# A mixture-of-experts stage in 86 fixed blocks of 256 rows, its weights split two stages earlier

## What was changed

The expert stage is a new function. It has 86 blocks of 256 rows; from the counts of the routing stage it works out which expert each block belongs to and which entries of the table it takes. Blocks with even numbers go up through the list, those with odd numbers go down from its end, so that each of two weight buffers changes its expert seldom; the weights, in parts already, and the biases are fetched by indirect DMA, the weights only where a block's expert differs from that of two blocks before (the index is out of bounds otherwise). ScalarE reads each hidden bank twice, once whole and once as the high part, in place of a cast on VectorE. The parts are made ahead of time, in 32 pieces of 128 by 1024: 20 in the edges' stage, 12 at the end of the routing stage; they lie in DRAM in between. The cuts of the edges' stage are loaded and made for each group. The radial layers work on two groups of edges in one product with block-diagonal weights, and the routing stage's steps are at most 4 groups long.

```diff
+BT = 2
+BR = BT * P
+XMAX = -(-CAP // BR)
+STRIDE = XMAX * BR
+BLOCKS = (N - EXPERTS) // BR + EXPERTS
+SLOTS = STRIDE + BR // EXPERTS * BT
+PIECE = 1024
+W_ROW = 4 * PIECE
+GE_PIECES = 20
...
-SUPERS = (1, 1, 2, 4, 4, 4, 8, 8, 8)
+SUPERS = (1, 1, 2, 4, 4, 4, 4, 4, 4, 4, 4, 4)
...
+def split_views(d):
+    for rows, home in (("w1_rows", "XN"), ("w2_rows", "out")):
+        d[rows] = d[home].rearrange("n c -> (n c)")[0:EXPERTS * P * W_ROW].rearrange("(r x) -> r x", x=W_ROW)
+def piece(d, c):
+    e, half = c // 4, c % 2
+    name, rows = ("moe_w1", "w1_rows") if c % 4 < 2 else ("moe_w2", "w2_rows")
+    mine = d[rows][e * P:(e + 1) * P, :]
+    return (d[name][e, :, half * PIECE:(half + 1) * PIECE], mine[:, half * PIECE:(half + 1) * PIECE],
+            mine[:, (2 + half) * PIECE:(3 + half) * PIECE])
...
+                def seg_rows(n):
+                    if n >= 2:
+                        sp.wait_ge(cuts_made, n - 1)
+                    sp.dma_start(seg[n % 2][:, :], d["dst_seg"][:, n * P:(n + 1) * P]).then_inc(seg_in[n % 2], 16)
+                def whole_piece(c):
+                    if c >= 2:
+                        sp.wait_ge(parts_out[c % 2], 32 * (c // 2))
+                    sp.dma_start(whole[c % 2][:, :], piece(d, c)[0]).then_inc(whole_in[c % 2], 16)
+                def parts_of(c):
+                    sp.wait_ge(low_ready, c + 1)
+                    sp.dma_start(piece(d, c)[1], high[c % 2][:, :].bitcast(F32)).then_inc(parts_out[c % 2], 16)
+                    sp.dma_start(piece(d, c)[2], whole[c % 2][:, :]).then_inc(parts_out[c % 2], 16)
...
                 for n in range(EG):
+                    if n >= 2:
+                        parts_of(n - 2)
                     if n + 2 < EG:
                         rows(n + 2)
+                        seg_rows(n + 2)
                     sp.wait_ge(shifted, n + 1)
                     for k, e in ((0, 0), (1, P - 1)):
                         sp.dma_start(tops[k][n * G * HEADS:(n + 1) * G * HEADS].rearrange("(q o) -> q o", o=1), top[n % 2][:, e:e + 1]).then_inc(tops_out[n % 2], 16)
+                    whole_piece(n)
...
+                def cuts(n):
+                    t, made = seg[n % 2], cut[n % 2]
+                    dve.wait_ge(seg_in[n % 2], 16 * (n // 2 + 1))
+                    then(dve.tensor_tensor(made[:, 1:P], t[:, 1:P], t[:, 0:P - 1], ALU.not_equal))
+                    dve.tensor_scalar(made[:, 1:P], made[:, 1:P], -FAR, None, ALU.mult).then_inc(cuts_made, 1)
+                def low_part(c):
+                    dve.wait_ge(high_ready, c + 1)
+                    dve.tensor_tensor(whole[c % 2][:, :].bitcast(FR), whole[c % 2][:, :], high[c % 2][:, :].bitcast(F32), ALU.subtract).then_inc(low_ready, 1)
...
+                    if n < EG:
+                        cuts(n)
                     if 0 <= n - 1 < EG:
                         scans(n - 1)
                     if 0 <= n - 2 < EG:
                         normalise(n - 2)
+                    if 0 <= n - 3 < GE_PIECES:
+                        low_part(n - 3)
...
+                    if 0 <= n - 3 < GE_PIECES:
+                        c = n - 3
+                        act.wait_ge(whole_in[c % 2], 16 * (c // 2 + 1))
+                        act.activation(high[c % 2][:, :], whole[c % 2][:, :], ACT.Copy).then_inc(high_ready, 1)
...
-            return [(v, k) for v, k in (((u, 1),) if odd else ((u - 1, 2), (u, 0))) if 0 <= v < EG]
+            return divmod(n - 2, 4) if 0 <= n - 2 < 2 * EG else None
...
+                left = 4 * EXPERTS - GE_PIECES
+                def whole_piece(i):
+                    if i >= W:
+                        sp.wait_ge(parts_out[i % W], 32 * (i // W))
+                    sp.dma_start(whole[i % W][:, :], piece(d, GE_PIECES + i)[0]).then_inc(whole_in[i % W], 16)
                 for u in range(EG - 6, EG):
                     if u + 4 < EG:
                         radial_in(u + 4)
                     radial_out(u)
+                    if u >= EG - W:
+                        whole_piece(u - EG + W)
+                for i in range(left):
+                    sp.wait_ge(low_ready, i + 1)
+                    sp.dma_start(piece(d, GE_PIECES + i)[1], high[i % W][:, :].bitcast(F32)).then_inc(parts_out[i % W], 16)
+                    sp.dma_start(piece(d, GE_PIECES + i)[2], whole[i % W][:, :]).then_inc(parts_out[i % W], 16)
+                    if 1 <= i and i - 1 + W < left:
+                        whole_piece(i - 1 + W)
...
+                    if q == SG - 1:
+                        dve.tensor_copy(s.counts[:, :], run[:, SG, :])
...
+                def radial_layer(v, k):
+                    w, src = ((m1[:, :], rbf[v % 2]), (m2[:, :], r1), (m3[:, 0, :], r2), (m3[:, 1, :], r2))[k]
+                    at = 4 * v + k
+                    if v == 0:
                         pe.wait_ge(m_in, 48)
                     if k == 0:
-                        pe.wait_ge(rbf_in[u % 2], 16 * (u // 2 + 1))
-                    if at > 1:
-                        pe.wait_ge(radial_empty, at - 1)
-                    pe.matmul(radial[0:P if k == 2 else H1, :], w[:, :], src[:, :], start=True, stop=True).then_inc(radial_full, 1)
+                        pe.wait_ge(rbf_in[v % 2], 32 * (v // 2 + 1))
+                    emptied = at if k in (1, 2) else at - 1
+                    if emptied > 0:
+                        pe.wait_ge(radial_empty, emptied)
+                    pe.matmul(radial[k % 2][:, :], w, src[:, :], start=True, stop=True).then_inc(radial_full, 1)
...
+def stage_experts(nc, d, s, psum):
...
+    R, RT, RING, LAG, NB = 6, 8, 4, 2, 4
+    HC = HID // P
+    FR = mybir.dt.float32r
+    K = BLOCKS
...
+            @block.gpsimd
+            def _(pool):
...
+                def gather(k):
+                    if k >= R:
+                        pool.wait_ge(scattered[k % R], 16 * BT * (k // R))
+                    pool.wait_ge(tab_in[k % RT], 16 * (k // RT + 1))
...
+                def scatter(k):
+                    pool.wait_ge(y_ready, k + 1)
...
+                def biases_of(k):
+                    if k >= NB:
+                        pool.wait_ge(biased, k - NB + 1)
...
+                def first_weights(k):
+                    if k >= 2:
+                        pool.wait_ge(hidden_used, (k - 1) * HC)
+                    pool.indirect_dma_start(
+                        out=w1[k % 2][:, :], out_offset=None, in_=d["w1_rows"].bitcast(FR),
+                        in_offset=bass.IndirectOffsetOnAxis(ap=weights[:, k:k + 1], axis=0),
+                        bounds_check=EXPERTS * P - 1, oob_is_err=False).then_inc(w1_in[k % 2], 16)
...
+                for k in range(K + LAG):
+                    if k + 1 < K:
+                        first_weights(k + 1)
+                    if k >= LAG:
+                        scatter(k - LAG)
+                    if k + 3 < K:
+                        gather(k + 3)
+                    if k + 5 < K:
+                        entries_of(k + 5)
+                    if k + 2 < K:
+                        biases_of(k + 2)
+                    if k + 1 < K:
+                        second_weights(k + 1)
...
+            @block.scalar
+            def _(act):
+                def turned_rows(k):
+                    act.wait_ge(turned, k + 1)
+                    act.activation(x_raw[:, :, :], x_bank, ACT.Copy)
+                    act.activation(x[0][:, :, :], x_bank, ACT.Copy).then_inc(x_ready, 1)
+                def deviation(k):
+                    act.wait_ge(stats_ready, k + 1)
+                    act.activation(sd[:, k % 2, :], mv[:, k % 2, :, 1], ACT.Sqrt, bias=s.eps[:, 0:1]).then_inc(sd_ready, 1)
+                def result_out(k, j):
+                    act.wait_ge(result_full, BT * k + j + 1)
+                    if k >= 2 and j == 0:
+                        act.wait_ge(y_ready, k - 1)
+                    act.activation(y[k % 2][:, j, :], result[(BT * k + j) % 3][:, 0:C], ACT.Copy, scale=chance(k, j)).then_inc(result_used, 1)
+                def hidden_out(k, f):
+                    i = k * HC + f
+                    act.wait_ge(hidden_full, i + 1)
+                    if i >= RING:
+                        act.wait_ge(h_split, i - RING + 1)
+                    bank = hidden[i % 4][:, 0:BR]
+                    act.activation(h_raw[:, i % RING, :], bank, ACT.Relu, bias=b1_of(k, f))
+                    act.activation(h[0][:, f, :], bank, ACT.Relu, bias=b1_of(k, f)).then_inc(hidden_used, 1)
+                deviation(0)
+                for k in range(K):
+                    turned_rows(k)
+                    if k:
+                        result_out(k - 1, 0)
+                    if k + 1 < K:
+                        deviation(k + 1)
+                    if k:
+                        result_out(k - 1, 1)
+                    act.wait_ge(biases_in[k % NB], 16 * (k // NB + 1))
+                    for f in range(HC):
+                        hidden_out(k, f)
+                for j in range(BT):
```

(157 more changed lines are left out.)

193 lines of the change are left out of this document (156 added, 37 removed).

## The computation

```python
# inside _L0_ffn_ref: T = 20000, D = 256, E = 8
logits = x @ gate_w + gate_b
probs = jax.nn.softmax(logits, axis=-1)
idx = jnp.argmax(probs, axis=-1)
prb = jnp.take_along_axis(probs, idx[:, None], axis=1)[:, 0]
pos = (jnp.cumsum(one_hot, axis=0) * one_hot).sum(-1).astype(jnp.int32) - 1
kept = pos < C                       # C = ceil(1.25 * T / E) = 3125
buf = jnp.zeros((E, C, D), dtype=h.dtype).at[idx, pos_safe].set(x, mode='drop')
hmid = jax.nn.relu(jnp.einsum('ecd,edf->ecf', buf, w1) + b1[:, None, :])   # 256 to 1024
ybuf = jnp.einsum('ecf,efd->ecd', hmid, w2) + b2[:, None, :]               # 1024 to 256
y_tok = ybuf[idx, pos_g] * (prb * kept)[:, None]
# inside _L1_gnn_ref, over the edges; its first three layers are worked out early
r = jax.nn.silu(edge_rbf @ M1)       # 16 to 64
r = jax.nn.silu(r @ M2)
r = jax.nn.silu(r @ M3)
```

## Baseline

| what | us |
|---|---|
| median time | 3315.3 |
| the profiled execution: time, span | 3313.12, 3311.0 |
| PE busy, of the span | 2828.2 (85%) |
| DVE busy | 2349.1 (71%) |
| ACT busy | 1685.7 (51%) |
| POOL busy | 1373.0 (41%) |
| first and last high-by-low product of the second expert layer start at | 676.2, 1866.8 |

### One profiled run, no edit

One profiled execution on the slowest core, in us unless ns is written; L12 is line 12 of the kernel. 1 busy time (PEld: TensorE's weight loads), 2 busy tenths in 40 slices (PEclk: granted clock), 3 DMA queues, 4 the chain that ended last, 5 costly groups with the idle time before them and its releaser, 6 DMA issues. The chain is left out here.

```text
span 3311.0 us, 55017 instructions
## 1 busy us (share of the span) xinstructions
PE 2828.2 (85%) x19056; PEld 2528.2 (76%) x19056; DVE 2349.1 (71%) x5767; ACT 1685.7 (51%) x3514; POOL 1373.0 (41%) x1290
## 2 busy tenths in 40 slices
PE   7874797099999999999999588885989915999997
PEld 5763332099999999999999566664779915999997
DVE  6864564278888888888888567775977767555654
ACT  4752665145444444445454277765977710444443
POOL 7777267623343334333433345521111101555552
PEclk9986898599999999999999899997999958999999
DMA  7842674301221212121210133314756610111110
GB/s 248 239 101 90 185 207 130 102 30 47 66 81 54 75 52 77 60 84 59 78 38 21 41 100 101 110 59 130 237 183 229 228 57 12 37 46 46 43 44 30
DMA packets 146920, 319.30 MB, mean 96 GB/s; under 512 B 66972, under 2 KB 71694, under 8 KB 144000
## 3 DMA queue, kind: packets, MB, share of 16 engines
q1 hardware_dynamic: 80736, 150.44, 15.1%
q0 software_dynamic: 65280, 144.12, 13.5%
q10 hardware_dynamic: 624, 21.18, 1.9%
HBM read 228.61 MB, written 131.81 MB: 109 GB/s over the span
## 5 line engine op out<-in xcount | busy, mean ns | idle before, releaser
L1336 PE MATMUL bank<-moe_w_high,moe_h_high 128*128 128x256 f32 x1600 | 465.2, 291 | 14.1 <-DVE moe_h_low L1302 12.1
L1337 PE MATMUL bank<-moe_w_low,moe_h_high 128*128 128x256 f32 x1600 | 453.1, 283 | 0.0
L1338 PE MATMUL bank<-moe_w_high,moe_h_low 128*128 128x256 f32 x1600 | 453.0, 283 | 0.0
L1118 POOL DMA_INDIRECT scratch_X<-moe_rows,moe_tab x200 | 220.4, 1102 | 559.9 <-DVE moe_rows L1265 511.1
L1187 ACT ACTIVATE moe_h_raw<-bank,moe_b 128x320 f32<-128x320 f32 x640 | 334.9, 527 | 221.6 <-PE bank L1338 216.8
L1336 PE MATMUL bank<-moe_x_high,moe_w_high 128*128 128x320 f32 x1280 | 396.6, 310 | 2.4 <-DVE moe_x_low L1288 2.4
L1337 PE MATMUL bank<-moe_x_low,moe_w_high 128*128 128x320 f32 x1280 | 396.3, 310 | 0.0
L1338 PE MATMUL bank<-moe_x_high,moe_w_low 128*128 128x320 f32 x1280 | 396.2, 310 | 0.0
L1108 POOL DMA_INDIRECT moe_rows<-scratch_X,moe_tab x200 | 252.1, 1260 | 221.5 <-DMA moe_tab<-scratch_moe_table 159.6
L1336 PEld LDWEIGHTS bank<-moe_w_high,moe_h_high 128*128 128x128 f32 x1600 | 306.7, 192 | 20.0 <-DVE moe_h_low L1302 16.3
L1337 PEld LDWEIGHTS bank<-moe_w_low,moe_h_high 128*128 128x128 f32 x1600 | 307.2, 192 | 0.0
(11 more groups left out here) (388 smaller groups left out, 7798.8 us busy)
## 6 DMA issues: line engine op xcount, KB each, us to landing
rt_rows<-scratch_X SPq DMA_DIRECT2D x40, 512.0 KB, 6.9
scratch_D<-moe_zeros SPq DMA_DIRECT2D x40, 512.0 KB
ns_rows<-scratch_X SPq DMA_DIRECT2D x40, 512.0 KB
ns_dd<-scratch_D POOLq DMA_DIRECT2D x40, 512.0 KB, 5.1
nu_rows<-scratch_X SPq DMA_DIRECT2D x40, 512.0 KB, 3.6
out<-nu_base POOLq DMA_DIRECT2D x40, 512.0 KB
moe_w_raw<-in_moe_w SPq DMA_DIRECT2D x16, 1024.0 KB
rt_comp<-in_sh_row SPq DMA_DIRECT2D x80, 128.0 KB
```

What stands on the lines that cost most here:

```text
L1118: pool.indirect_dma_start(out=DST, out_offset=bass.IndirectOffsetOnAxis(ap=entry(i, k, j, 0), axis=0), in_=rows[r][:, j, :], in_offset=Non ...
L1336: pe.matmul(out, a[0][sa], b[0][sb], start=start, stop=False)
L1337: pe.matmul(out, a[0][sa], b[1][sb], start=False, stop=False)
L1338: return pe.matmul(out, a[1][sa], b[0][sb], start=False, stop=stop)
```

## On the chip

Change in run time: -4.7%.

The changed kernel takes 3165.79 us (median of 4 runs, 3160.74 to 3170.77) against 3315.88 us before: ratio 0.9533, 95% interval 0.9509 to 0.9557, faster by 150 us. The profiled execution has a span of 3159.0 us, 152 us less than before.

A forecast was written before the change was run, and what follows sets the result against it. The prediction took TensorE to bound the expert stage; its terms, -168 + 22 + 15 + 45 - 15 - 10 = -111 us against 3315.88 us before, gave 3205 us, range 3130 to 3300.

The forecast's parts named there:

- 12.0 us for a block of 256 rows: Expert stage: 11.0 us for 96 products of 256 columns plus 1.0 us for four transposes; 86 blocks take 1032 us.
- The shorter last block: End of the expert stage: the last block, now shorter, gives 10 us.
- 22 us for hand-offs: Expert stage: stalls of 0.25 us a block were allowed for, +22 us.
- 15 us for changes of expert: Expert stage: six later changes of expert, whose 4 MB of stored parts come between blocks, +15 us.
- the 0.474 us assumed for them: Expert stage: each of ScalarE's 16 readings a block takes at most 0.474 us; ScalarE needs 9.7 us against 12.0.
- Forecast +45 us: Edges' stage: each of 20 rounds pays 2.2 us for subtraction, cut, ScalarE copy, 1.5 MB traffic and queued cuts.
- -15 us for a third fewer radial steps: Routing stage: TensorE is busy 47.6 of 50 us, so fewer radial steps give back about 15 us.
- the tail unchanged: Routing stage's end: last table writes halve, but 12 pieces, 18 MB, take about 80 us at 219 GB/s; no net change.
- -168: Expert stage: computing 22,016 rows instead of 25,600 removes 168 us, from 1200 us to 1032 us.

## Afterwards

### Why the prediction held, and where its terms missed

**The cause of the gain is the number of rows, at TensorE's pace.** The forecast took the expert stage to be bound by TensorE, scaled its cost by product columns and came to 12.0 us for a block of 256 rows, 1032 us for 86. The new stage takes 1033.5 us, 12.0 us a block, and TensorE is busy 300.00 of 300 us in its middle. With the block count set to 100, so that 25,600 rows are computed as before, the kernel took 3331.94 us and the stage 1200.6 us: 14 blocks cost 167.1 us, for which the forecast had 168; the stage was then 17.0 us shorter than the old one, and the whole kernel 16 us slower than before. Of the 184.1 us that the stage lost, 167 come from computing 22,016 rows instead of 25,600. The other 17.0 us are waits of TensorE for VectorE and ScalarE that the old stage had and the new one has not: TensorE was idle 23.1 of 1217.6 us before and 2.0 of 1200.6 us with 100 blocks, and busy 4.2 us more. The forecast had no term for them. The shorter last block, forecast at 10 us, shows behind the last result: from there to the first gather of the message stage are 18.0 us instead of 23.6.

**The stalls that were allowed for did not come.** The forecast added 22 us for hand-offs and 15 us for changes of expert. TensorE's list of waits is empty from 700 to 1720 us. This is the step that failed in the stage: 37 us of cost that measured nothing. The readings by ScalarE take 0.52 us, more than the 0.474 us assumed for them, yet the engine is busy only 68% of the time (204.92 of 300 us), because its records overlap: the two groups of readings alone sum to 211.5 us.

**The edges' stage: right in size, in part by luck.** Forecast +45 us, measured +47.8. The forecast put 2.2 us on each of 20 rounds for a subtraction, a cut, a copy on ScalarE, 1.5 MB of traffic and the row of cuts behind 1 MB of parts. The last of these is most of it, and it is not even: VectorE waits 72.2 us in 14 waits for this 8 KB load, 57.6 us of it in six rounds before 200 us, 9.0 to 10.6 us each. In these six rounds ScalarE's queue also copies 2.1 MB of x beside the stores. Later in the stage a load behind the same stores is used 4.4 us after its issue. With the rows loaded whole ahead of the loop, pieces and copies kept, the kernel took 3129.04 us and the stage gave back 34.6 us. With the pieces gone and the rows loaded round by round, copies kept, the routing started at 342.3 us, as before the change; that run took away the stores ahead of the load and also its late issue, which waits for VectorE's subtraction, so it does not tell these two apart, and none was run without the copies. The 72.2 us of waits cost less than their sum, as the loop's last group came 65.6 us later (its last exponential starts at 351.1 instead of 285.5) while the tail of the stage became shorter: GpSimd's last scatter of the loop's results came 43 us behind that group before (at 328.3 us) and comes 25 us behind it now (at 375.6). The Trainium skill, "DMA: Bandwidth & Descriptors", section "Queues, rings and completion order", says that each DMA engine takes the descriptors of a ring in ring order. The trace is in keeping with it, as the load issued 1.7 us after the stores is used 13.5 us after its issue, but it does not show the order by itself: the 4.4 us above are behind stores too.

**The routing stage and its tail: the sizes were off both ways.** The forecast had -15 us for a third fewer radial steps and the tail unchanged. The transposes of the stage end 27.5 us sooner after its start, but the tail is 20.9 us longer, net -6.6 us against -15. The step that failed is the tail. It was priced by two things, fewer last writes and 18 MB of pieces at 219 GB/s, and taken to stay as it was. In the trace GpSimd issues its 160 table writes, from 456 us on without a pause at about 1.4 us each. Its last write starts 265.2 us after the stage's first transpose, 275.7 before: the writes did not keep up with the transposes, and 17 of the 20.9 us of longer tail are the distance from the last transpose to the last write (84.6 us instead of 67.6); the other 3.9 us lie between the last write and the experts. The 12 pieces, at 296 GB/s, are issued by 643 us and are nearly hidden under the writes, whose last starts at 656.4 us. With 20 products doubled (3174.63 us) TensorE ended 8.9 us later and the experts 10.4 us later, so TensorE is not without effect; how much of the tail is whose stays open. That the pairing gave 27.5 us was not tested by itself.

**Sum.** Forecast -168 + 22 + 15 + 45 - 15 - 10 = -111 us, measured -150 us (-152 us between the profiled executions). The edges were 3 us worse and the routing with its tail 8 us worse than said. The experts' stage was 53 us better: 37 us of stalls not paid and 17 us of old waits gone, less 1 for the rows. Behind it the last block gave 6 us (the 6.1 us in the table of stretches), 4 fewer than said, and the rest of the kernel 3 us, for which there was no term. The time lies in the range, in its faster half, although the experts' terms were 53 us off.

### What to carry to other kernels

Where one engine is busy in every window of a stage, price a change of its work by the columns it computes, and take stalls from the waits that the trace lists, not as a fixed allowance. A small load that an engine needs every round should not be issued behind large stores whose release comes from the same engine's last round: here this cost 34.6 us, with most of the waiting in the rounds in which another queue copied 2.1 MB as well, and loading the 160 KB once ahead of the loop removes it. Work moved into the tail of a stage is cheap only as long as something else holds that tail: 20 more pieces there made it 74 us longer, while in the edges' stage, with the small load out of the way, they cost some 13 us.

### What the runs showed that was not expected

The profile page's line of HBM reads grew from 228.61 to 596.38 MB, while the bytes on the DMA queues grew only from 319.30 to 401.32 MB. With 14 blocks more, whose weights are not fetched since the index is out of bounds, the two lines read:

```profile
DMA packets 167897, 403.55 MB, mean 121 GB/s; under 512 B 72678, under 2 KB 76918, under 8 KB 164720
...
HBM read 660.70 MB, written 165.37 MB: 248 GB/s over the span
```

The reads grew by 64.3 MB and the queues' bytes by 2.2 MB. 28 skipped fetches of 2.1 MB are 58.7 MB, and the skipped gathers of rows and the real ones of biases make up the rest (3.7 and 1.9 MB); the line of writes grew by 3.67 MB, the size of 28 skipped scatters. So the line of HBM reads counts a skipped fetch at its full size, and the queues' bytes are the ones to read. That a skipped fetch costs TensorE nothing is seen in the same run: 11.9 us a block.
